# One order of work in three feed-forward output layers, with one cast sent to a different buffer

## What was changed

The cast of tile 5's `y2` (chain index j = 5, and likewise 9 and 13) goes into XO, with a semaphore of its own for its transposition, instead of into the buffer that the next xo load writes (j = 5) or into `y2T` (j = 9, 13). The separate code for the second layer of block 0 goes, and all three run the same loop. In that loop VectorE's `step_e(j + 3)` stands ahead of `out_add(4b + 1)`, and ScalarE's `y2` of the first chain stands one round before the end of the quads. SyncE issues the loads in the order in which the chains use them. For block 0 this also puts VectorE's work on a chain together, where before the steps of chains 6 and 7 and of 7 and 8 were interleaved, and puts `first_sums` and `y2_sums` ahead of the last additions as in block 1.

```diff
 def y2_bf(j):
-    if j < 6:
+    if j < 5:
         return Sb[ca_of(j)]
+    if j % 4 == 1:
+        return XO[:, 0:512].bitcast(BF16)
...
 # load_cx
-                elif i == 5:
-                    e.wait_ge(s_yt[1], yt(5))
-                elif i > 5:
+                elif i > 4:
                     e.wait_ge(s_y2, j)
...
 # load_xr
+                if i < 12 and i % 4 == 1:
+                    e.wait_ge(s_yj, 4 * i + 12)
...
 # SyncE
             load_ca(5)
-            load_xr(0)
-            load_xr(1)
+            load_cx(5)
+            load_ca(6)
             e.wait_ge(s_rb, 4)
             e.dma_start(S[0][:, :], _ap(b2_d, 0, [[0, 128], [1, D]])).then_inc(s_b2, 16)
-            load_ca(6)
-            load_cx(5)
-            store_x1(5)
-            load_cx(6)
-            load_ca(7)
-            store_out(0)
...
-            for b in (1, 2):
+            load_xr(0)
+            for b in range(3):
                 i = 4 * b + 4
-                load_xr(4 * b)
-                store_out(4 * b - 1)
-                store_x1(i)
-                load_xr(4 * b + 1)
-                load_cx(i + 1)
-                load_ca(i + 2)
+                if b:
+                    load_xr(4 * b)
+                    store_out(4 * b - 1)
+                    load_cx(i)
+                    load_ca(i + 1)
+                    store_x1(i)
+                    load_cx(i + 1)
+                    load_ca(i + 2)
                 store_x1(i + 1)
                 load_cx(i + 2)
                 load_ca(i + 3)
+                load_xr(4 * b + 1)
                 store_x1(i + 2)
                 store_out(4 * b)
                 load_cx(i + 3)
...
 # VectorE
-            step_a(6)
-            step_b(6)
-            step_c(6)
-            step_a(7)
-            step_b(7)
-            step_c(7)
-            step_d(6)
-            step_e(6)
-            out_stats(0)
-            out_add(0)
-            step_a(8)
-            out_stats(1)
-            step_d(7)
-            step_e(7)
-            step_b(8)
-            step_c(8)
-            out_add(1)
-            step_d(8)
-            step_e(8)
-            out_stats(2)
-            first_sums(1)
-            out_add(2)
-            y2_sums(1)
-            for b in (1, 2):
+            for b in range(3):
                 j = 4 * b + 5
...
+                else:
+                    step_a(j + 1)
                 step_b(j + 1)
...
                 step_d(j + 3)
+                step_e(j + 3)
                 out_add(4 * b + 1)
-                step_e(j + 3)
-                if b == 1:
-                    first_sums(2)
+                if b < 2:
+                    first_sums(b + 1)
                 out_stats(4 * b + 2)
-                if b == 1:
-                    y2_sums(2)
+                if b < 2:
+                    y2_sums(b + 1)
                 out_add(4 * b + 2)
...
 # ScalarE, y2(j)
-                if 6 <= j <= 8:
+                if j > 5 and j % 4 == 1:
+                    e.wait_ge(s_out[1], 16 * ((j - 1) // 2 - 2))
+                elif 6 <= j <= 8:
                     e.wait_ge(s_hmm, 32)
...
 # ScalarE, the quads' loop over t
+                        if t == 7:
+                            y2(j)
-                y2(j)
                 y2_turn(j)
                 y2(j + 1)
```

More of the change, by code:

```diff
@@ L107, in yt @@
 def yt(j):
-    return 16 * ((j + 1) // 2)
+    return 16 * len([k for k in range(1, j + 1) if k % 2 == j % 2 and k not in (5, 9, 13)])
 F = fill_table()
@@ L285, in build_nc @@
         s_qp = sem("s_qp")
+        s_yj = sem("s_yj")
         s_qs = sem("s_qs")
@@ L657, in sync_prog @@
             load_ca(5)
-            load_xr(0)
-            load_xr(1)
+            load_cx(5)
+            load_ca(6)
             e.wait_ge(s_rb, 4)
             e.dma_start(S[0][:, :], _ap(b2_d, 0, [[0, 128], [1, D]])).then_inc(s_b2, 16)
-            load_ca(6)
-            load_cx(5)
-            store_x1(5)
-            load_cx(6)
-            load_ca(7)
-            store_out(0)
[L668 to L677, removed]
-            for b in (1, 2):
-                i = 4 * b + 4
-                load_xr(4 * b)
-                store_out(4 * b - 1)
-                store_x1(i)
-                load_xr(4 * b + 1)
-                load_cx(i + 1)
-                load_ca(i + 2)
+            load_xr(0)
+            for b in range(3):
+                i = 4 * b + 4
+                if b:
[6 more added lines that the diff above has]
+                    load_ca(i + 2)
                 store_x1(i + 1)
@@ L697, in sync_prog @@
                 load_xr(4 * b + 3)
-                if b == 1:
-                    load_cx(i + 4)
-                    load_ca(i + 5)
                 store_out(4 * b + 2)
@@ L848, in pool_prog @@
             chain(4)
[L849 to L860, removed]
-            for b in (1, 2):
+            for b in range(3):
                 j = 4 * b + 5
-                ro(4 * b - 1)
-                chain(j - 1)
+                if b:
+                    ro(4 * b - 1)
+                    chain(j - 1)
                 chain(j)
@@ L1014, in hidden @@
                     e.wait_ge(s_yt[1], yt(4 * b + 3))
+                    if b:
+                        e.wait_ge(s_yj, 16 * b)
                 if m == 0:
@@ L1510, in s_block @@
                     e.wait_ge(s_yt[1], yt(15))
+                    e.wait_ge(s_yj, 48)
                     e.wait_ge(s_x1[0], 128)
@@ L1607, in vector_prog @@
-            first_sums(1)
-            out_add(2)
-            y2_sums(1)
-            for b in (1, 2):
-                j = 4 * b + 5
[L1612 to L1637, removed]
+            for b in range(3):
+                j = 4 * b + 5
+                if b:
+                    out_stats(4 * b - 1)
+                    quad_sum(b, 1, 1)
+                    quad_z(b, 0)
+                    quad_sum(b, 1, 2)
+                    out_add(4 * b - 1)
+                    for t in range(1, 8):
+                        quad_v(b, t - 1)
+                        quad_sum(b, t, 3)
+                        if t == 1:
+                            step_a(j)
+                        if t in (2, 3):
+                            step_b(j, t - 2)
+                        if t == 4:
+                            step_c(j)
+                        if t == 5:
+                            step_d(j)
+                        if t == 6:
+                            step_e(j)
+                        if t == 7:
+                            step_a(j + 1)
+                        quad_sum(b, t, 4)
+                        quad_z(b, t)
+                        if t < 7:
+                            quad_sum(b, t + 1, 1)
+                            quad_sum(b, t + 1, 2)
+                    quad_v(b, 7)
+                else:
+                    step_a(j + 1)
@@ L1833, in y2_turn @@
                 e.dma_start_transpose(_ap(y2T[(i // 4) % 2], (i % 4) * 128, [[KO * 512, 128], [512, KO], [1, 128]]),
-                                      y2_bf(j)[:, :]).then_inc(s_yt[j % 2], 16)
+                                      y2_bf(j)[:, :]).then_inc(s_yj if j in (5, 9, 13) else s_yt[j % 2], 16)
             def first_evict(ps, kk):
@@ L1967, in scalar_prog @@
                     y2(5)
[L1968 to L1973, removed]
-                y2(j)
-                y2_turn(j)
-            out_norm(2)
             def quad_copy(b, t):
@@ L1996, in quad_gelu @@
                                  bias=b1c[:, mg:mg + 1]).then_inc(s_gel, 1)
[L1998 to L2007, removed]
-                j = 4 * b + 5
-                y2(j)
+            for b in range(3):
+                j = 4 * b + 5
+                if b:
+                    for t in range(9):
+                        if t < 8:
+                            quad_copy(b, t)
+                            quad_vs(b, t)
+                        if t == 0:
+                            out_norm(4 * b - 1)
+                        else:
+                            quad_gelu(b, t - 1, 0)
+                            quad_gelu(b, t - 1, 1)
+                        if t == 7:
+                            y2(j)
                 y2_turn(j)
```

## What the kernel has to compute

```python
def mix(x, gate_W, value_W, gamma, beta):        # x: 2 x 8192 x 1024
    v = einsum('bld,ed->ble', x, value_W)
    stacked = stack([v] + [roll(v, -s, axis=1) for s in (-32, -16, -4, -1, 1, 4, 16, 32)], axis=2)
    gates = sigmoid(einsum('bld,ed->ble', x, gate_W)).reshape(B, L, 9, D)
    return layernorm(sum(stacked * gates, axis=2)) * gamma + beta

def ffn(x, W1, b1, W2, b2, scale):               # D = 1024, H = 4096
    ...                                          # m1, m2: products of token rows 1 to 16
    h = x @ W1.T + scale * x @ m1.T + b1
    h = gelu(h, approximate=False)
    return h @ W2.T + scale * h @ m2.T + b2

x = x + layernorm(mix(layernorm(x), gate_W, value_W, gamma, beta))   # x1
x = x + layernorm(ffn(layernorm(x), W1, b1, W2, b2, scale))          # layernorm(x1) is y2
```

## The kernel as it stood

| what | value |
|---|---|
| median of 3 runs | 1113.37 us |
| lowest and highest run | 1057.34 and 1117.67 us |
| profiled execution, its own time | 1057.02 us |
| its span on the slowest core | 1055.4 us |
| spans of the 8 cores | 1045.9 to 1055.4 us |
| granted TensorE clock of the cores, mean | 0.990 to 0.998 |
| TensorE matmul busy | 1012.3 us, 96% of the span |
| VectorE, ScalarE, GpSimd busy | 70%, 38%, 25% |

### Its profile

One profiled execution on the slowest core, in us unless ns is written; L12 is line 12 of the kernel. 1 busy time (PEld: TensorE's weight loads), 2 busy tenths in 40 slices (PEclk: granted clock), 3 DMA queues, 4 the chain that ended last, 5 costly groups with the idle time before them and its releaser, 6 DMA issues.

```text
span 1055.4 us, 16845 instructions; the slowest of 8 cores (1045.9 to 1055.4 us)
## 1 busy us (share of the span) xinstructions
PE 1012.3 (96%) x5761; PEld 564.9 (54%) x5800; DVE 738.2 (70%) x832; ACT 402.0 (38%) x581; POOL 260.0 (25%) x428
## 2 busy tenths in 40 slices
PE   3999999999999999999999999997999899999996
PEld 2566666666664444444444444435864487444443
DVE  3747556756665889889889898567867687745444
ACT  4735454545444453332333334013641254124301
POOL 5332232322211354142322010332023211320011
PEclk9999999999999999999999999988999999999999
DMA  9598999976755679998985489464126403531002
GB/s 213 136 193 144 117 126 150 128 122 99 163 97 111 152 182 178 237 188 194 199 212 127 163 274 289 117 166 152 42 75 176 129 22 94 156 110 41 1 21 100
DMA packets 105331, 147.64 MB, mean 140 GB/s; under 512 B 47960, under 2 KB 64344, under 8 KB 105248
## 3 DMA queue, kind: packets, MB, share of 16 engines
q1 hardware_dynamic: 41408, 96.74, 29.3%
q0 software_dynamic: 21600, 39.33, 25.9%
q10 hardware_dynamic: 42240, 10.49, 7.5%
HBM read 150.12 MB, written 25.26 MB: 166 GB/s over the span
## 4 chain that ended last, share of the span: by engine, by line
PE 71%; DVE 9%; DMA 7%; issue 5%; POOL 4%; ACT 3%; SPq 0%; POOLq 0%; DVEq 0%; ACTq 0%
PE G L968 49%; PE Fp L1168 8%; PE Fp L1022 5%; DMA S<-w 2%; DMA S<-an_d 2%; DVE w2t L1410 1%; PE Fp L1053 1%; DMA y2T<-y2T 1%; PE G L947 1%; DVE bnb L1267 1%; DMA S<-xo 1%; DVE bnb L1268 1%; POOL chs L721 1%; DMA xs<-xin 1%; DVE Fp L1422 1%
## 5 line engine op out<-in xcount | busy, mean ns | idle before, releaser
L968 PE MATMUL G<-y1A,wb 128*128 128x352 bf16 (+1 forms) x1680 | 250.0, 312 | 0.0
L968 PE MATMUL G<-y1B,wb 128*128 128x512 bf16 x1097 | 241.8, 379 | 1.4 <-ACT gb L1889 0.2
L968 PEld LDWEIGHTS G<-y1A,wb 128*128 128x128 bf16 x1680 | 164.3, 98 | 85.5
L1323 DVE TENSOR_TENSOR gb<-gb,v 128x2048 f32<-128x2048 f32 x60 | 137.5, 2291 | 98.4 <-ACT gb L1887 70.1
L968 PEld LDWEIGHTS G<-y1B,wb 128*128 128x128 bf16 x1120 | 109.4, 98 | 130.8 <-issue 0.9
L1053 PE MATMUL Fp<-w2t,h 128*128 128x512 bf16 x768 | 169.2, 383 | 4.8 <-DVE S L1437 4.3
L1332 DVE TENSOR_TENSOR acc<-acc,gb 128x1024 f32<-128x1024 f32 (+1 forms) x120 | 149.8, 1248 | 17.0 <-DVE gb L1323 5.9
L749 POOL DMA_DIRECT2D wb<-wg x140 | 77.0, 551 | 281.8 <-PE G L968 257.2
L1889 ACT ACTIVATE gb<-G 128x1024 f32<-128x1024 f32 x72 | 73.8, 1025 | 156.0 <-PE G L968 151.3
L1053 PEld LDWEIGHTS Fp<-w2t,h 128*128 128x128 bf16 x768 | 75.4, 99 | 97.7 <-issue 9.8
L1022 PE MATMUL Fp<-y2T,w1t 128*128 128x512 bf16 x500 | 110.9, 379 | 0.6
(11 more groups left out here) (160 smaller groups left out, 1068.9 us busy)
## 6 DMA issues: line engine op xcount, KB each, us to landing
wb<-wg POOLq DMA_DIRECT2D x140, 256.0 KB, 6.6
HX<-w SPq DMA_DIRECT2D x19, 512.0 KB, 6.7
xs<-xin SPq DMA_DIRECT2D x17, 512.0 KB, 6.4
R<-w SPq DMA_DIRECT2D x17, 512.0 KB, 9.6
an_d<-an SPq DMA_DIRECT2D x16, 512.0 KB, 7.9
S<-xo SPq DMA_DIRECT2D x16, 512.0 KB, 4.1
S<-an_d SPq DMA_DIRECT2D x16, 512.0 KB, 6.6
x_d<-S SPq DMA_DIRECT2D x16, 512.0 KB, 3.5
```

The source lines that it names most:

```text
L968: t = e.matmul(G[g % 2][:, b * 512:b * 512 + n], wt[:, ko * 128:(ko + 1) * 128], src[:, ko * w + c:ko * w + c + n], start=(ko == 0), stop= ...
L1323: t = e.tensor_tensor(gp, gp, _ap(vv, 32 - s, [[WB, 128], [2 * s, 2], [1, 1024]]), MUL)
```

## Timing with the edit

Faster: a run takes 1.0% less time than it did.

The changed kernel took 1045.07 us, the median of 4 runs (1043.89 to 1045.73). Against the kernel before on the same chip (1057.34 and 1053.72 us) the ratio is 0.990, 95% interval 0.9866 to 0.9933: some 10 us, or 1.0%, within the 2% that counts as no change. Runs like its other two, 1113.37 and 1117.67 us, are left out of the ratios here, as those of that length whose cores are on record had a whole die at a granted clock of only 0.92 to 0.96.

What follows compares the result with a forecast made beforehand. The prediction took TensorE, busy 96% of the span, to bound the kernel. Its terms were 9 us in block 0's second layer and 4 us in block 1's: 1057.0 - 9 - 4 = 1044 us, range 1037 to 1053.

Steps and rivals of the forecast that it cites:

- What bounds: Whole kernel: TensorE, busy 96% of the span; only its losses at the second layers' seams, about 21 us, can be won.
- First layer: Second layer of block 0: earlier an_d and xo loads bring additions and last transposition forward; 9 us won.
- The additions: Block 0: first addition ends near 685 us instead of 688; second, behind the whole eighth chain, near 702 us.
- the last transposition: End of block 0's second layer: it lands near 710 us instead of 720.6.
- Most of the slow clock: Block 0: most of the slow clock behind the removed 2.0 and 3.3 us waits goes too, within the 9 us.
- the new wait: Block 0: TensorE waits about 3 us for the second addition, where it waited almost nothing before.
- at the entry to the quads: Block 0, end of its second layer: TensorE's 2.0 us wait and 3.3 us of the 3.8 go.
- Second layer: Block 1: statistics ahead of the addition bring the last transposition some 4 us forward; 2.3 us wait, clock, small waits go: 4 us.
- The third layer: Second layer of block 2: it had no wait to lose, so nothing is won.
- The rival: Block 0: early xo load delays the first an_d load, both additions come late, waits and slow clock eat the gain: 1060 us.
- The sum: Whole kernel: 1057.0 - 9 - 4 = 1044 us, for an execution as undisturbed as the profiled one.

## Afterwards

### Why the time came out so, and which steps of the forecast missed

The main cause: at the end of the second layer of blocks 0 and 1 TensorE stood at the entry to the next stage, the quads, for the last of four transpositions and for work that needs it. This transposition shared the DMA engines with two 512 KB loads for later chains and took 5.8 to 8.2 us on the eight cores; with the change it takes 3.7 to 3.9 and starts earlier, and TensorE waits there no more than 0.5 us at a time. Moving these two loads alone in the kernel before gave 0.65% (ratio 0.9935, 0.9904 to 0.9966) of the 1.0% that the whole change gives (0.990, 0.9866 to 0.9933).

In block 1 the two loads are nearly all of it. From its second layer to block 2's it took 109.4 to 111.7 us on the eight cores before, 106.8 to 107.8 with the two loads moved and nothing else, and 106.8 with the whole change. In block 0 they are a part: with these loads moved alone the transposition still took 4.3 to 5.6 us, and TensorE waited 2.8 to 3.7 us for the first `quad_z`, VectorE's first combination of products in the quads, which waits for the third addition. There the order of the first loads and the order of work count as well. With the old loads and the old buffer of the cast in block 0 and all else as changed, the kernel lost a third of its gain again (0.9935, 0.9919 to 0.9951): step d of the first chain waited 5.2 to 10.4 us for its second load, xo, and TensorE 0.7 to 8.6 us for the first addition. With the new loads and the old order of work in block 0 the first addition cost nothing, but the first `quad_z` cost 2.3 to 3.7 us; that kernel's time was 0.07% above the whole change's, inside the intervals (0.9907).

The parts cover for each other. With the last chain's statistics behind the addition again nothing was lost (ratio 0.9900), and with the two loads alone put back where the kernel before issues them nothing (0.9902). Only with the loads, the casts and the order all as before in blocks 1 and 2 did the waits there return, and 4.7 us with them (0.9945).

The forecast, point by point:

- What bounds: TensorE, with the loss at the seams of the second layers and in the clock behind its waits. Right: spans differ by 11.5 us, and TensorE's waits in the three layers fell from 14 us to 6.4 on the slowest cores.
- First layer (block 0's), 9 us forecast: too much. The change in block 0 alone measured 5.8 us, and in the profile of the whole change block 1's second layer starts 7.2 us earlier. The additions came as forecast: the first near 685 us, done at 684.3, the second near 702, done at 701.7, with a wait of some 3 us for it and 3.48 in the trace; the last transposition landed at 706.0, ahead of the 710 forecast. The step that failed is the price of the slow clock. "Most of the slow clock" was put down as won, and the new wait was counted as 3 us of waiting alone. On the slowest core before, the matmuls behind the old waits lost 2.3 us (64 in 16.27 us instead of 13.97) and 2.8 us (40 smaller ones in 7.2 us instead of 4.4). The forecast's 3.6 us for the second of these took in the slow clock of the wait itself, which costs nothing. With the change, the 64 matmuls behind the new wait took 16.64 us, a loss of 2.7. So 2.4 of 5.1 us were won, half and not most.
- A smaller miss: at the entry to the quads, where the forecast left nothing, short waits of 1.3 us remain. By the traces of the two slowest cores the first layer adds up to 4.1 won at the first addition, 3.3 lost at the second, 4.2 won at the entry and 2.4 of clock, 7.4 us.
- The new wait's price shows across the cores of one execution. From the start of block 0's second layer to that of block 1's it took 107.3 to 108.0 us on the three cores that waited 0.6 to 1.3 us at that place, 111.1 on a core that waited 3.5 us without a slow clock behind it, and 112.0 to 113.2 on the three that waited 3.5 us with one. Spans and granted clock of two cores of the first kind and two of the last:

```profile
core 3: 1036.4 us, clock 0.998
core 4: 1036.5 us, clock 0.998
core 5: 1043.9 us, clock 0.994
core 6: 1042.7 us, clock 0.997
```

- Second layer (block 1's), 4 us forecast: the size was right, 4.1 us in the profile and 4.7 by the run without the change there. The reason was at best half of it. The forecast gave it to the statistics ahead of the addition, which bring the last transposition forward; it does start 5 us earlier by them, but undone alone, that cost nothing. What the forecast didn't look at was the transposition's length, 5.8 to 7.4 us beside two loads and 3.7 to 3.8 without. With these loads put back and the order of work kept nothing was lost either, so the new order is enough as well; whether the statistics alone would do in the kernel before was not run.
- The third layer was to gain nothing: right, from the start of block 2's second layer to the end it took 167.5 us instead of 167.7.
- The rival, that the early xo load delays the first an_d load: it did not happen. VectorE waited 0.35 us for that load, and 1.70 us instead of 0.95 for the last load of W2.
- The sum, 13 us off 1057.0, gave 1044; the profiled execution took 1045.5, 11.5 us less.

The transposition that ScalarE issues at the end of block 1's second layer took 5.8 to 7.4 us beside two loads that SyncE issues, and 3.0 to 3.1 us in the same kernel with these loads moved. The Trainium skill, in "DMA: Bandwidth & Descriptors", section "Issuing engines are not separate DMA queues", says that DMAs issued by different engines run on the same 16 DMA engines and interleave there. The traces agree, by these numbers.

The 64 matmuls behind the new wait of 3.48 us took 16.64 us instead of 13.97, and the granted clock from 700 to 740 us was 0.91. The Trainium skill, in "TensorE: Matmul & The Clock Gate", Part 1: The HAM clock gate, says that the clock is gated by how busy TensorE has been recently, with 1.2 and 2.4 GHz as its two levels. The rows agree in part: slower matmuls follow many of the waits over 2 us here, though not each, as on another core of the same execution the 64 matmuls behind a wait of 3.48 us took 13.97 us.

### What to carry to other kernels

When an engine stands at the entry to a stage, look at what the transfer that it waits for shares the DMA engines with: a prefetch that isn't needed for tens of microseconds can be issued a few microseconds later, behind the transfer that is needed now, for two moved lines. When a change has several parts that each make slack in the same place, undoing one can show nothing; undo them together, or put one alone into the kernel before. And when a forecast moves a wait rather than removing it, price the slow clock behind the new wait as it was priced behind the old one.

### What the runs showed of the hardware

- A 128x1024 bf16 transposition by DMA at the end of a block's second layer landed 3.0 to 3.9 us after its issue where the two 512 KB loads did not run beside it (with the whole change, and in block 1 with these loads moved alone), and 5.8 to 8.2 us in the kernel before, where they did. On two of the cores the loads themselves took 4.1 to 8.7 us there.
- A wait of TensorE doesn't always bring the slow clock. In one execution of the changed kernel four cores waited 3.5 us at the same place, and the 64 matmuls behind it took 13.97, 15.44, 15.49 and 16.64 us; a core that waited 2.7 us took 13.97. In the kernel before, two cores took 15.59 us after 2.3 us of wait. What tells these cases apart was not tried.
